# The drain of attention: the last image's output turned in banks of its own, its logits behind the boundary, the third batch of routing a turn sooner

### Which function is being tuned?

```python
h = tok(...)                                   # 16 images x 256 tokens x 256 features
h = h + attention(layernorm(h))                # 16 heads of 16, softmax over the 256 tokens of an image
y = layernorm(h)
logits = y @ router_w + router_b               # 16 experts
vals, idx = top_k(softmax(logits), 2); vals /= vals.sum(-1) + 1e-9
pos = (cumsum(oh_e, axis=0) * oh_e).sum(1) - 1 # place of each choice in its expert's list
within = pos < C                               # C = 640 slots for each expert
out = h + y + mlp_shared(y) + sum over choices within (vals * mlp_expert(y))   # mlp: silu(y@wg) * (y@wu) @ wd
```

### What does the change do?

The last image (15) has its attention output turned as soon as it is copied, in the two banks that scores no longer use, and its projection input in a third. Its `y` is written into `xn`, now kept until `experts`; its store, transposes, logits and the addition of `y` to `h_tok` move into `experts`, the transposes and logits in front of shared unit 0. The third batch is counted and summed in turn 15 and its steps on VectorE come up to a turn sooner; the rows of images 6 and 7 are both made in turn 15, with a second buffer. In `experts` the sums of the last batch are made after the first step of unit 1, and VectorE does its places, slots, gates and the rows of images 12 and 13 ahead of the third step of unit 1.

```diff
 # attend
-    LOOPS = range(0, C + 3)
+    LOOPS = range(0, C + 2)
+    LAST = C - 1
+    ROUTE[-1].update(sums=(LAST, 5), place=(LAST, 7), again=(C, 0), rows=(C, 1), slot=(C, 2), gates=(C, 3))
+    IN_Z = ROUTE[:-1]
-    HOTS = {w + 9: w for w in range(router.LISTED)}
+    HOTS = {w + 9: (w,) for w in range(router.LISTED - 2)}
+    HOTS[LAST] = (router.LISTED - 2, router.LISTED - 1)
...
 # attend, SyncE
-                if real(u):
+                if real(u) and u < LAST:
                     sp.wait_ge(y_ready, u + 1)
...
-            sp.wait_ge(router.y_stored, 16 * C)
 # attend, VectorE
             def last_y():
                 dve.wait_ge(ln2_rstd, 1)
-                dve.wait_ge(yt_ps, C - 1)
-                dve.wait_ge(router.y_stored, 16 * (C - 1))
                 for t in range(QT):
-                    last = TS(y[:, t], h_tok[:, QT * (C - 1) + t], ...
+                    last = TS(xn[:, t], h_tok[:, QT * (C - 1) + t], ...
...
-                    if i == 4 and real(t):
+                    if (i == 4 and real(t) and t < LAST) or (c, i) == (C, 2):
                         normalize_o(t, 0)
-                    if i == 6 and real(t):
+                    if (i == 6 and real(t) and t < LAST) or (c, i) == (C, 2):
                         normalize_o(t, 1)
 # attend, TensorE, step 1
+                        if t == LAST:
+                            pe.wait_ge(o_ready, 2 * t + 2)
+                            o_transposed(t, 0, S2B)
+                            o_transposed(t, 1, S2B + 1)
+                        if u == LAST:
+                            y_transposed(u - 1)
+                            listed(LISTS[c])
                         w = u - 1
                         if real(w):          # logits of image w
...
 # attend, TensorE, step 3
-                        if real(t):
+                        if t == LAST:
+                            pe.wait_ge(on_ready, 2 * t + 2)
+                            pe.wait_ge(v_ready, C)
+                            four(X, on).then_inc(ont_ps, 1)
+                        elif real(t):
...
 # experts, TensorE
+            def last_logits():
+                QT = router.QT
+                pe.wait_ge(router.y_ready, C)
+                for dt in range(DT):
+                    for q in range(QT):
+                        last = nc.tensor.transpose(turned_bank[:, (QT * dt + q) * P:(QT * dt + q + 1) * P],
+                                                   y_last[:, q, dt * P:(dt + 1) * P], ident[:])
+                last.then_inc(router.yt_ps, 1)
+                pe.wait_ge(router.yt_ready, C)
+                for q in range(QT):
+                    for dt in range(DT):
+                        t0 = NTOK - QT * P + q * P
+                        last = mm(turned_bank[:, q * E:(q + 1) * E], y_t[:, dt, t0:t0 + P], router.rw[:, dt],
+                                  start=(dt == 0), stop=(dt == DT - 1))
+                last.then_inc(router.lg_ps, 1)
...
+            last_logits()
             for i in range(NU + 1):
                 if i < NU:
                     gate_up(i)
-                if i == 0:
-                    pe.wait_ge(router.hot_ready, TAIL + 1)
-                    router.sums(sums_bank).then_inc(router.sums_ps, 1)
 # experts, gate_up, after step (i, j)
+                    if (i, j) == (1, 0):
+                        pe.wait_ge(router.hot_ready, TAIL + 1)
+                        router.sums(sums_bank).then_inc(router.sums_ps, 1)
 # experts, ScalarE
+            act.wait_ge(router.yt_ps, C)
+            A_(y_t[:, :, NTOK - router.QT * P:], turned_bank.rearrange("p (t s) -> p t s", t=DT),
+               ACT.Copy).then_inc(router.yt_ready, 1)
+            act.wait_ge(router.lg_ps, C)
+            A_(router.logits(C - 1), turned_bank[:, 0:router.QT * E], ACT.Copy).then_inc(router.lg_ready, 1)
             router.exponentials(act, TAIL)
 # experts, VectorE
-                        if (i, j) == (1, 0):
+                        if (i, j) == (1, 2):
                             dve.wait_ge(router.pos_ready, TAIL + 1)
                             router.places(link, 0)
                             router.places(link, 1)
                             router.rows_in_tile(link, TAIL)
                             router.slots(link, TAIL)
                             hot(12)
-                        if (i, j) == (1, 1):
+                            hot(13)
                             router.gates(dve, link, TAIL)
-                        if (i, j) == (1, 2):
-                            hot(13)
 # experts, GpSimd, after the rows of images 8 to 11
+            pool.wait_ge(router.y_ready, C)
+            ht = h_tok[:, T - router.QT:]
+            G.tensor_tensor(ht, ht, y_last[:], ALU.add).then_inc(last_added, 1)
```

More of the change, by code:

```diff
@@ L549, in bias_product, with attend @@
         last.then_inc(self.bias_ps, 1)
-def attend(nc, h_dram, weights, ident, bank_all, psum, h_tok, y_t, y_dram, wide_r, raw, router, shared_w):
+def attend(nc, h_dram, weights, ident, bank_all, psum, h_tok, xn, y_t, y_dram, wide_r, raw, router, shared_w):
     S, C, D = h_dram.shape
@@ L622, in attend @@
                                           weights.bias_rows)
-        xn = sb("xn", [P, QT, D])
         xt = sb("xt", [P, 2, DT, S], F32R)
@@ L646, in attend @@
                            for n in range(4)]]
+        n = P + router.NSLOT
+        router.rows_of.append([router.row_pair(wide_r[:, room + n * m:room + n * (m + 1)]) for m in range(4)])
         h_first = sem("h_first")
@@ L665, in attend @@
         ont_ps, ont_hi, ont_lo = sem("ont_ps"), sem("ont_hi"), sem("ont_lo")
-        pj_ps, h1_ready, ln2_stat, y_ready = sem("pj_ps"), sem("h1_ready"), sem("ln2_stat"), sem("y_ready")
-        r_done, yt_ps, yt_ready = sem("r_done"), sem("yt_ps"), sem("yt_ready")
-        lg_ps, list_added = sem("lg_ps"), sem("list_added")
+        pj_ps, h1_ready, ln2_stat, r_done = sem("pj_ps"), sem("h1_ready"), sem("ln2_stat"), sem("r_done")
+        y_ready, yt_ps, yt_ready, lg_ps = router.y_ready, router.yt_ps, router.yt_ready, router.lg_ps
+        list_added = sem("list_added")
         sw_loaded, sw_high = sem("sw_loaded"), sem("sw_high")
@@ L679, in bank_of, with sums_bank, hot_buffer, ont_bank @@
             return X if n >= EARLY else (POB, Y, S2B)[which]
-        def sums_bank():
-            return psum[Z][:, S:S + QT * BI * E]
+        def sums_bank(k):
+            return psum[S1B + 1][:, 0:QT * BI * E] if k == len(ROUTE) - 1 else psum[Z][:, S:S + QT * BI * E]
+        def hot_buffer(w):
+            return w // (router.LISTED - 1)
+        def ont_bank(n):
+            return X if n == LAST else Y
         def list_bank(w):
@@ L834, in _, with counted @@
             split_max(0, 1)
+            def counted(k):
+                pool.wait_ge(router.picked, k + 1)
+                need(pool, router.sums_ps, k)
+                router.count(pool, link, nc.gpsimd, k)
             for c in LOOPS:
                 e, d, u = c + 4, c + 1, c - 2
+                if ROUTE[-1]["chosen"][0] == c:
+                    counted(len(ROUTE) - 1)
                 if real(e):
@@ L852, in _ @@
                     GT(ht, ht, y[:], ALU.add).then_inc(r_done, 1)
[L853 to L856, removed]
+                for w in HOTS.get(c, ()):
+                    if hot_buffer(w):
+                        pool.wait_ge(s2_ps, 2 * NP * LAST)
+                    else:
+                        need(pool, router.list_ps, w)
+                    router.hot_rows(pool, nc.gpsimd, w, hot_buffer(w), router.rows_hot)
+                for k, at in enumerate(IN_Z):
                     if at["chosen"][0] == c:
[L858 to L861, removed]
+                        counted(k)
+            pool.wait_ge(r_done, LAST)
         @block.scalar
@@ L926, in _ @@
                             need(act, pj_ps, u)
-                            A_(flat(ot[:, 0]), psum[Y], ACT.Copy).then_inc(ont_hi, 1)
+                            A_(flat(ot[:, 0]), psum[ont_bank(u)], ACT.Copy).then_inc(ont_hi, 1)
                         if real(u - 1):
@@ L965, in _ @@
                             act.wait_ge(router.sums_ps, k + 1)
-                            router.copy_places(sums_bank())
+                            router.copy_places(sums_bank(k))
                     for k in {(C - 1, 7): (0,), (C, 1): (1, 2)}.get((c, i), ()):
@@ L1001, in normalize_o @@
                 need(dve, ont_ps, n)
-                o_v = psum[(Y, Z)[q]].rearrange("p (h r) -> p h r", h=NH)
+                o_v = psum[(S2B + q if n == LAST else (Y, Z)[q])].rearrange("p (h r) -> p h r", h=NH)
                 link(nc.vector.reciprocal(den[:], o_v[:, :, DH]))
@@ L1041, in last_y @@
                 dve.wait_ge(ln2_rstd, 1)
-                dve.wait_ge(yt_ps, C - 1)
-                dve.wait_ge(router.y_stored, 16 * (C - 1))
                 for t in range(QT):
-                    last = TS(y[:, t], h_tok[:, QT * (C - 1) + t], mv[:, 1, t, 0:1], rstd[:, 1, t:t + 1],
```

(83 more changed lines are left out.)

### Where does the old version spend its time?

The page is one execution under the profiler, slowest core; times in us unless marked ns, Lnnn a source line. Parts: engine busy times, 40 slices in busy tenths (PEclk is TensorE's granted clock), DMA queues, the critical chain, the costliest instruction groups (busy, mean ns, idle before and its releaser), DMA issues. The chain is left out here.

```text
span 895.8 us, 19608 instructions
## 1 busy us (share of the span) xinstructions
PE 809.3 (90%) x7206; PEld 696.6 (78%) x7206; DVE 616.2 (69%) x1352; ACT 485.2 (54%) x1080; POOL 506.4 (57%) x650
## 2 busy tenths in 40 slices
PE   4265699999999999999898898999999999999998
PEld 3265577777777677777565778999999999999887
DVE  6999356688888989988754686665565565464276
ACT  5555222677676666666554233565665665665432
POOL 1999223425544547764456754367777777773700
PEclk9676798899999999999887699999999999999999
DMA  9333488676866565555302302266777667662582
GB/s 307 106 67 73 105 127 93 108 107 99 148 102 96 84 93 85 86 85 86 51 15 72 110 1 61 85 133 156 126 138 169 122 129 182 120 126 31 59 282 95
DMA packets 107527, 96.72 MB, mean 108 GB/s; under 512 B 30024, under 2 KB 104616, under 8 KB 107432
## 3 DMA queue, kind: packets, MB, share of 16 engines
q1 hardware_dynamic: 90584, 73.66, 39.2%
q0 software_dynamic: 15360, 21.15, 14.8%
q10 hardware_dynamic: 1488, 0.66, 0.4%
HBM read 40.99 MB, written 28.65 MB: 78 GB/s over the span
## 5 line engine op out<-in xcount | busy, mean ns | idle before, releaser
L1828 PE MATMUL bank<-xt,split 128*128 128x320 f32 (+4 forms) x1440 | 239.3, 324 | 3.8 <-DVE xt L1977 1.7
L1828 PEld LDWEIGHTS bank<-xt,split 128*128 128x128 f32 (+1 forms) x1440 | 217.6, 181 | 15.8 <-issue 4.8
L1025 DVE TENSOR_REDUCE mx<-bank 128x2 f32<-128x512 f32 x256 | 164.7, 686 | 44.3 <-PE bank L1210 43.8
L955 ACT ACTIVATE pr<-bank 128x512 f32<-128x512 f32 x256 | 139.7, 598 | 43.1 <-PE bank L1214 42.0
L2059 DVE TENSOR_TENSOR hf<-bank,sg 128x320 f32<-128x320 f32 (+5 forms) x123 | 63.6, 517 | 140.2 <-ACT sg L1951 138.2
L2115 POOL DMA_INDIRECT sum_scratch<-yb,sum_row x75 | 119.4, 1592 | 49.9 <-ACT yb L1930 31.9
L1951 ACT ACTIVATE sg<-bank 128x320 f32<-128x320 f32 (+5 forms) x123 | 56.7, 461 | 125.4 <-PE bank L1828 122.4
L1859 PE MATMUL bank<-split,hid 128*128 128x256 f32 (+1 forms) x1008 | 124.5, 283 | 0.0
L1859 PEld LDWEIGHTS bank<-split,hid 128*128 128x128 f32 (+1 forms) x1008 | 121.2, 189 | 0.5
L2106 POOL DMA_INDIRECT xg<-y_scratch,sum_row x80 | 86.2, 1077 | 54.7 <-issue 19.8
L1210 PE MATMUL bank<-split 48*128 48x256 f32 x512 | 101.2, 312 | 10.4 <-DVE mx L1025 6.0
(11 more groups left out here) (227 smaller groups left out, 1365.0 us busy)
## 6 DMA issues: line engine op xcount, KB each, us to landing
split<-raw SPq DMA_DIRECT2D x189, 128.0 KB, 4.8
raw<-in_L_ffn_w_gate_dram SPq DMA_DIRECT2D x16, 352.0 KB, 3.6
raw<-in_L_ffn_w_up_dram SPq DMA_DIRECT2D x16, 352.0 KB, 4.2
sum_scratch<-zero SPq DMA_DIRECT2D x1, 4736.0 KB, 17.6
y_scratch<-y SPq DMA_DIRECT2D x16, 256.0 KB, 3.0
raw<-in_L_ffn_w_down_dram SPq DMA_DIRECT2D x16, 256.0 KB, 4.8
h_scratch<-h_out SPq DMA_DIRECT2D x30, 128.0 KB, 2.7
out_dram<-h_tok SPq DMA_DIRECT2D x7, 512.0 KB, 4.1
```

Of the source, the lines that this page charges most:

```text
L955: A_(pr[:, 2 * (i % 4) + k].rearrange("p t s -> p (t s)"), psum[S2B + k], ACT.Exp, scale=SCALE).then_inc(p_ready, 1)
L1025: nc.vector.tensor_reduce(mx[:, :, 2 * j + k], psum[S1B + k].rearrange("p (t s) -> p t s", t=QT), AX.X, ALU.max).then_inc(s1_max, 1)
L1828: last = mm(psum[bank + q % 2][0:FW[f], 0:cw], gu[:, l, dt, g, f * P:f * P + FW[f]], x_view(i, r)[:, dt, c0:c0 + cw], start=(m == 0), stop ...
```

### How long did it take before?

| | us |
|---|---|
| median of 3 runs (891.4 to 893.54) | 893.38 |
| the profiled execution | 897.56 |
| its span in the profile | 895.8 |
| TensorE matmul busy | 809.3 (90%) |
| VectorE busy | 616.2 (69%) |
| ScalarE busy | 485.2 (54%) |
| GpSimd busy | 506.4 (57%) |

### What happened to the run time?

Slower: a run takes 0.78% more time than it did.

The changed kernel takes 899.9 us (median of 9 runs, 897.85 to 902.46) against 893.34 us for the kernel before (9 runs, 890.12 to 897.64): a ratio of 1.0078, 95% interval 1.0054 to 1.0103, so 4.8 to 9.2 us slower.

The account below looks back on a forecast made before the run. The prediction took TensorE to set the end once attention has drained. Its terms, 1 + 0.5 + 4.7 - 0.3 + 0.5, were summed to about 6.5 us, taking 893.4 to 899.9 us, between 895.0 and 903.5.

Parts of the forecast that it names:

- Time and direction: Whole kernel: 893.4 us becomes 899.9 us; chances 0.82 slower, 0.08 within 0.3%, 0.10 faster.
- The block's first wait: Ahead of unit 2: TensorE asks for image 13's rows at 533.04, ready at 535.3 us; stall about 2.1 us.
- The second wait: In unit 2: TensorE asks for image 14's rows at 536.74, now ready at 541.5 us; stall about 2.6 us.
- lost clock: The stalls of TensorE in the shared units may lower its clock, costing 0.5 us.
- The sums in TensorE's busy path: The counts' matmuls leave a gap of TensorE for its busy path, costing 0.5 us.
- a wait that vanishes: In the shared units: a TensorE wait disappears, taking 0.3 us off the two stalls' 4.7 us.
- nearly without a gap: From 504.65 us TensorE works through the shared units almost without idling, so any wait there is paid in full.
- Unit 0 starts 1 us later: At the end of attention: unit 0 starts 0.5 to 1.5 us later, taken as 1 us.
- the time of the boundary between the two functions: Between attention and unit 0: the boundary comes only about 2 us sooner.
- The 3.5 us of serial transposes, copy and logits: Between the boundary and unit 0: the last image's serial work now follows the boundary, about 3.5 us.
- The last `y`: At the end of attention: the last image's y comes some 1.5 us sooner, as some waits are removed.
- VectorE gets through its pile in time: In unit 1: VectorE finishes before TensorE asks; with y 3 us sooner and higher clock, 890.5 us; chance faster 0.10.

### Why was the prediction right in its time and wrong in its first terms?

The main cause of the outcome is VectorE's order in unit 1. The change puts about 7 us of VectorE work (places, slots, the one-hot rows of images 12 and 13, the gates; 527.39 to 534.58 us in the changed kernel) into one block ahead of the third step of unit 1. TensorE asks for those rows before the block is through, and the rows of image 14 and the `hf` of that step queue behind it. With that order alone in the kernel before, the time was 899.94 us, a ratio of 1.0056 (1.0029 to 1.0083); with the order put back in the changed kernel it was 893.84 us, 0.9985 (0.9961 to 1.0009). The whole change gave 1.0078 (1.0054 to 1.0103). Both of these trials also move the sums of the last batch; with the block alone moved, one step sooner on VectorE, the changed kernel took 897.62 us, 1.0028 (1.001 to 1.0047).

- **Time and direction: 899.9 us and slower were forecast, and 899.9 us was measured.** That the two agree to the tenth is luck. The terms of the sum add to 6.4 and not 6.5, the medians differ by 6.6 and the two profiles, cut at the same instructions, by 5.8. And two terms were wrong and offset each other: up to unit 0 the forecast had 1 us more, the profiles have 2.5 more in turn 15 and 1.7 less in the drain. For the shared units it had 5.4 more, and they have 5.0.

- **The block's first wait: right.** The forecast was that the rows of image 13 move from 530.7 to 535.3 us while TensorE asks at 533.04, a stall of 2.1 (2.3 by these two numbers). The distance from the down projection of unit 0 to unit 2 grew from 5.16 us (528.70 to 533.86) to 7.50 (527.08 to 534.58), by 2.34. Of it, 0.41 and 1.07 us are waits that the timeline marks on the rows. The list of image 12 between them ran at a granted clock of 1.00, that of image 13 after them at 0.50, in 1.07 us for four matmuls that took 0.64.

- **The second wait: right in size, wrong in kind.** A stall of 2.6 us before the list of image 14 was forecast, and 0.5 for lost clock, 3.1 together. What came was no stall of note: the first step of unit 2 ran at a granted clock of 0.50 (1.2 GHz) and took 5.47 us and not 3.05, and the distance to the second step grew from 3.24 to 5.94, by 2.70. The two hide each other. The last row of image 14 was written at 539.55, the slow step ended at 540.05; at the full clock TensorE would have ended it near 537.6 and stood until 539.6 anyway. So, by this estimate, the slow clock cost only some 0.5 us by itself. The Trainium skill, in "TensorE: Matmul & The Clock Gate", section "What's actually happening", gives the clock two states, 1.2 GHz cold and 2.4 GHz busy; this step's 0.50 and the next one's 1.00 agree.

- **The sums in TensorE's busy path, 0.5: right.** Unit 1, from its first matmul to the down projection of unit 0, grew from 10.79 to 11.25 us. The 0.3 us that the forecast took off for a wait that vanishes has its like too: from unit 0 to unit 1 it was 13.26 us and became 12.94, though the wait marked there grew from 1.74 to 1.97. TensorE did not run nearly without a gap from unit 0 on, as the forecast had it: in the kernel before it was idle for 4.2 of the 55.2 us up to the first expert.

- **Unit 0 starts 1 us later: wrong.** Counted from turn 16's output projection it started 1.7 us sooner (20.21 us after it, 21.94 before; 19.9 to 21.0 in the three other kernels with the new drain). The failed step is the time of the boundary between the two functions. The forecast moved it by 2 us, but it came at 499.4 and no more near 504.6, 5.2 us sooner. The 3.5 us of serial transposes, copy and logits behind it were right. The last `y` was sized at 1.5 us sooner; counted from turn 16's output projection it came after 13.17 us (482.68 to 495.85) where it had taken 16.92 (482.71 to 499.63), 3.75 sooner. 2.84 of that lie ahead of the last output projection, which came 7.32 us after the one before it and not 10.16 (8.08 in the three other kernels with the new drain): both output transposes now follow each other without the list, the division and the bank between them. The rest is the gates, which no longer stand between that projection and the statistics of `y`. The last `y` was then no longer what the boundary waited for: it was done at 496.58, and VectorE's splits behind ScalarE's copy of y for unit 0 ended at 499.09. The forecast had this copy rightly behind the logits of the image before, but put its end about 3 us too late.

- **Turn 15: missing from the sum.** The sums of the third batch moved into the turn before the drain, where TensorE is busy. That turn took 20.3 and 20.8 us in the two kernels with the old attention and 21.1, 21.2, 21.2 and 22.8 in the four with the new one. At nearly the same granted clock it is 20.3 us (0.75) against 21.1 and 21.2 (0.76), 0.8 more, of which TensorE's busy time is 0.5. Over turn 15 and drain together the old ones need 42.3 and 42.8 us, the new ones 41.1 to 43.0. The changed kernel's own 22.8 belongs to the clock of that execution (0.63): two kernels with the same code up to unit 1 took 21.1 and 21.2. Why it was granted less is open. So of the 1 to 2 us that the drain saves, some 0.8 is handed back one turn earlier, and with the order in experts put back the kernel is not measurably faster than before (0.9985, interval 0.9961 to 1.0009).

- **VectorE gets through its pile in time, the way named for the other side: did not happen.** The block starts when the copy of x for unit 2 is split (526.25 + 1.23 us), and TensorE asks for its results one down projection later, 4.5 us, for 7 us of work. Moving the four lists one to two steps later on TensorE gave back part (897.58 us, 1.0029), since then VectorE's `hf` held it twice: that of the third step of unit 1, which the block delays, by 0.92 us, and the first of unit 2, behind the rows of image 14, by 1.01. Moving the block one step sooner on VectorE gave back as much (897.62 us, 1.0028), since then one wait of 1.08 us was left.

### What carries over to other kernels?

Before moving small work on an engine with time to spare, write down when each of its results is asked for and when the step in front of it can end at the earliest: VectorE was less than 70% busy over the whole, and 7 us put in one place still cost 5. What is taken off a drain and handed to the turn before it has to be counted there, if it runs on the engine that is busy: here 1 to 2 us were saved and 0.8 handed back. And where two profiles differ by less than their medians, compare distances between the same instructions stretch by stretch. A stretch with the same code shows how much of a difference is the clock of one execution: 21.10 against 18.20 us here before the drain, and 22.80 against 21.11 in turn 15.

### What was not expected of the hardware?

Short waits cost the clock in one place and not in another. After waits of 0.41 and 1.07 us, 1.7 us apart, the step that followed ran at 0.50; between the two waits the granted clock was still 1.00. After a single wait of 1.08 us (the block one step sooner) and after two of 0.92 and 1.01 us (the lists later) the steps took 3.04, 3.07 and 3.00 us, the full clock. And the first step of unit 1, after 1.73 to 2.28 us of waiting, took 4.58 or 4.59 us in five profiles and 3.02 in the sixth, in which the wait was 1.73; in the kernel before it was 1.74, and the step took 4.58. So the length of the wait alone does not tell it. What does is open. The same page of the Trainium skill, in the same section, says that how many matmuls run slow is "run-variable" for one and the same kernel. This case agrees: two kernels with the same code up to there took 21.10 us at a granted clock of 0.84 and 18.20 us at 1.00 for the same turn. The pair of 1.73 and 1.74 us comes from two different kernels and shows no more than that it fits.
